# The last three pairs of a pipelined graph-network kernel written out in an order of their own

**Profile.** How to read it: one execution, slowest core, us unless ns; L and a number is a source line. 1 busy time by engine, 2 the same in 40 slices (tenths; PEclk the granted TensorE clock), 3 DMA queues, 4 the chain that set the end, 5 groups by cost and what they waited for, 6 DMA issues and landing times. The chain is left out here.

```text
span 472.0 us, 11787 instructions
## 1 busy us (share of the span) xinstructions
PE 455.2 (96%) x3398; PEld 431.1 (91%) x3398; DVE 368.9 (78%) x1231; ACT 282.9 (60%) x584; POOL 307.5 (65%) x526
## 2 busy tenths in 40 slices
PE   8998999999999999999999999999999999999882
PEld 7898999999999999999999999999999999999871
DVE  4887888777788877788887778888777888877652
ACT  2636555667755565775556577555657655566642
POOL 3465666776766776676667666666766666777533
PEclk9999999999999999999999999999999999999997
DMA  7311022121122222112221110221221121111001
GB/s 238 143 44 47 2 68 68 67 70 38 31 68 69 67 67 67 30 36 67 67 67 67 67 34 33 67 67 67 67 67 31 36 68 58 56 35 35 23 23 45
DMA packets 20110, 27.90 MB, mean 59 GB/s; under 512 B 2544, under 2 KB 10992, under 8 KB 20080
## 3 DMA queue, kind: packets, MB, share of 16 engines
q1 hardware_dynamic: 19728, 27.53, 18.0%
q10 hardware_dynamic: 288, 0.00, 0.0%
q0 software_dynamic: 64, 0.00, 0.0%
HBM read 19.14 MB, written 8.39 MB: 58 GB/s over the span
## 5 line engine op out<-in xcount | busy, mean ns | idle before, releaser
L564 ACT ACTIVATE h_relu<-h_pre 128x512 f32<-128x512 f32 x64 | 40.4, 632 | 109.0 <-DVE h_pre L808 108.7
L307 PE MATMUL bank<-w2g_hi,sh_hi 128*128 128x256 f32 x256 | 77.4, 302 | 0.6 <-DVE sh_lo L823 0.6
L1002 POOL TENSOR_TENSOR ln_rstd<-ln_ve,neg_half 128x2 f32<-128x2 f32 x96 | 68.0, 708 | 7.6
L308 PE MATMUL bank<-w2g_lo,sh_hi 128*128 128x256 f32 x256 | 71.6, 280 | 0.0
L309 PE MATMUL bank<-w2g_hi,sh_lo 128*128 128x256 f32 x256 | 71.5, 279 | 0.0
L823 DVE TENSOR_TENSOR sh_lo<-bank,sh_hi 128x512 fp32r<-128x512 f32 x64 | 44.1, 690 | 32.5 <-ACT sh_hi L578 32.0
L1000 POOL TENSOR_TENSOR ln_ve<-ln_mv,eps_row 128x2 f32<-128x2 f32 x64 | 13.1, 204 | 77.5 <-DVE ln_mv L792 77.4
L382 PE MATMUL bank<-s_mat,h_norm 128*128 128x128 f32 x512 | 62.7, 276 | 0.6 <-ACT h_norm L571 0.6
L382 PEld LDWEIGHTS bank<-s_mat,h_norm 128*128 128x128 f32 x512 | 59.8, 192 | 0.9 <-ACT h_norm L571 0.8
L307 PE MATMUL bank<-w1T_hi,sx_hi 128*128 128x512 f32 x128 | 51.1, 400 | 0.6 <-DVE sx_lo L800 0.5
L307 PEld LDWEIGHTS bank<-w2g_hi,sh_hi 128*128 128x128 f32 x256 | 48.0, 188 | 2.9 <-issue 0.7
(11 more groups left out here) (103 smaller groups left out, 1298.5 us busy)
## 6 DMA issues: line engine op xcount, KB each, us to landing
x_in<-in_x_dram SPq DMA_DIRECT2D x32, 256.0 KB, 2.8
out_dram<-y SPq DMA_DIRECT2D x32, 256.0 KB, 2.1
adj_in<-in_adj_dram SPq DMA_DIRECT2D x32, 128.0 KB, 2.8
adjT<-in_adj_dram SPq DMA_DIRECT2D x32, 128.0 KB, 2.7
w1T<-in_L_gnn_W_dram SPq DMA_DIRECT2D x2, 256.0 KB, 4.4
w2T<-in_L_gnn_W_dram SPq DMA_DIRECT2D x1, 512.0 KB, 7.8
b_rows<-in_L_gnn_b_dram SPq DMA_DIRECT2D x1, 256.0 KB, 6.7
wq_nat<-in_L_gnn_Wq_w_dram SPq DMA_DIRECT2D x1, 256.0 KB, 5.8
```

What stands on the lines that cost most here:

```text
L307: pe.matmul(psum, hi, r_hi, start=start, stop=False)
L308: pe.matmul(psum, hi, r_lo, start=False, stop=False)
L1002: pool.tensor_tensor(rstd[:, :], ve[:, :], neg_half[:, :], ALU.pow).then_inc(rstd_done, 1)
```

**Old kernel.**

| | us |
|---|---|
| median of three runs | 475.01 (473.38 to 476.51) |
| the profiled execution, its own time | 473.76 |
| its span in the profile | 472.0 |
| PE busy | 455.2 (96%) |
| PE weight loads busy | 431.1 (91%) |
| VectorE busy | 368.9 (78%) |
| ScalarE busy | 282.9 (60%) |
| GpSimd busy | 307.5 (65%) |

**Reference program.**

```python
def hypergraph_conv(x, adj, W, b):        # H = (adj != 0), w = adj[:, 0, :]
    m = Be[:, :, None] * einsum('nce,nch->neh', H, einsum('ncd,hd->nch', x, W))
    return Dn[:, :, None] * einsum('nce,neh->nch', H, m) + b
...
h = layer_norm(relu(hypergraph_conv(x, adj, W1, b1)), gamma, beta)
x = layernorm(x + (hypergraph_conv(h, adj, W2, b2) + x))
query, keyt, value = x @ Wq.T + bq, x @ Wk.T + bk, x @ Wv.T + bv
weight = adj * exp(einsum('bqd,bkd->bqk', query, keyt))
weight = weight / sum(weight, axis=2, keepdims=True)
x = layernorm(x + einsum('bqk,bkd->bqd', weight, value))
```

**Patch.** The iterations after 31, and the order of iteration 32 and later on every engine, are replaced by one written-out order for the last pairs (k = 31). x1_bv, x1T, x1T_hi, x1T_lo, zT and y_pre get two buffers each (by the parity of the pair), and waits on them look two pairs back. Pair 30's transpose, z and scores, and graph 0 of S h of pair 31, use `b_first`; the scores of pair 31 are in `b_attn` (graph 0) and `b_first` (graph 1). Values, scores, exponential, weighing, attention, sums, layer norm and store of pair 31 are done graph by graph, with semaphores of their own; the weighing and the final normalisation of pair 31 are on VectorE, and its layer norm takes mean and rstd as they are, without a shift of its own. In the head the Wv split moves up on VectorE, ahead of the second convolution of pair 0, the sx split of pair 1 moves up on ScalarE and VectorE, and the residual of pair 1 moves up on GpSimd. `attention` on PE also waits for `y_pre_ready` of the pair before, in every pair.

```diff
-        x1_bv = sb("x1_bv", [P, G, D])
-        x1T = sb("x1T", [P, DC, G, C])
-        x1T_hi = sb("x1T_hi", [P, DC, G, C], F32R)
-        x1T_lo = sb("x1T_lo", [P, DC, G, C], F32R)
-        zT = sb("zT", [P, DC, G, C])
+        x1_bv = sb("x1_bv", [P, 2, G, D])
+        x1T = sb("x1T", [P, 2, DC, G, C])
+        x1T_hi = sb("x1T_hi", [P, 2, DC, G, C], F32R)
+        x1T_lo = sb("x1T_lo", [P, 2, DC, G, C], F32R)
+        zT = sb("zT", [P, 2, DC, G, C])
...
-        y_pre = sb("y_pre", [P, G, D])
+        y_pre = sb("y_pre", [P, 2, G, D])
...
+
+        def has_own_bank(p):
+            return isinstance(p.lap, int) and p.number == PAIRS - 2
+
+        def attn_bank(p):
+
+            return b_first if has_own_bank(p) else b_attn
+
+        last_score_bank = (b_attn, b_first)
+
+        def sh_bank(p, g):
+            return b_first if isinstance(p.lap, int) and p.number == PAIRS - 1 and g == 0 else b_conv2[g]
...
-            over_pairs(sp, iteration, start=1)
+            over_pairs(sp, iteration, start=1, end=PAIRS + LAG - 1)
+            for g in range(G):
+                sp.wait_ge(last_y_done, g + 1)
+                sp.dma_start(out[PAIRS - 1][:, g, :], y[:, (PAIRS - 1) % Y_RING, g, :]).then_inc(y_stored[(PAIRS - 1) % Y_RING], 16)
             for slot in range(Y_RING):
-                sp.wait_ge(y_stored[slot], 16 * (PAIRS // Y_RING))
+                sp.wait_ge(y_stored[slot], 16 * (PAIRS // Y_RING) + (16 if slot == (PAIRS - 1) % Y_RING else 0))
...
             def sh(p, g):
                 if p.exists():
                     wait(pe, h_ready[g], p.number + 1)
-                    wait(pe, u_ready[g], p.back(1).number + 1)
+                    if sh_bank(p, g) is b_conv2[g]:
+                        wait(pe, u_ready[g], p.back(1).number + 1)
+                    else:
+                        wait(pe, sx_lo_ready, PAIRS)
                     for hc in range(HC):
-                        last = pe.matmul(b_conv2[g][:, hc * C:(hc + 1) * C], h_norm[:, g, hc * P:(hc + 1) * P],
+                        last = pe.matmul(sh_bank(p, g)[:, hc * C:(hc + 1) * C], h_norm[:, g, hc * P:(hc + 1) * P],
                                          s_mat[:, p.slot, g, 0:C], start=True, stop=True)
                     last.then_inc(shT_done[g], 1)
...
                 if p.exists():
                     wait(pe, sh_hi_ready[g], p.number + 1)
                     wait(pe, sh_lo_ready[g], p.number + 1)
+                    if sh_bank(p, g) is not b_conv2[g]:
+                        wait(pe, u_ready[g], p.back(1).number + 1)
...
             def x1_transposed(p):
                 if p.exists():
                     wait(pe, x1_ready, p.number + 1)
-                    wait(pe, exp_done, p.back(1).number + 1)
+                    if has_own_bank(p):
+                        wait(pe, sh_lo_ready[0], PAIRS)
+                    else:
+                        wait(pe, exp_done, p.back(1 if attn_bank(p.back(1)) is b_attn else 2).number + 1)
                     for dc in range(DC):
                         for g in range(G):
-                            last = pe.transpose(b_attn[:, (dc * G + g) * C:(dc * G + g + 1) * C],
+                            last = pe.transpose(attn_bank(p)[:, (dc * G + g) * C:(dc * G + g + 1) * C],
                                                 x1[:, g, dc * P:(dc + 1) * P], ident[:, :])
                     last.then_inc(x1T_done, 1)
...
-            def attention(p):
+            def attention(p, first_ahead=FIRST_AHEAD):
                 if p.exists():
                     wait(pe, val_copied, p.number + 1)
                     wait(pe, pT_ready, p.number + 1)
                     for g in range(G):
-                        wait(pe, pre1_done[g], p.back(-FIRST_AHEAD).clamped + 1)
+                        wait(pe, pre1_done[g], p.back(-first_ahead).clamped + 1)
+                        wait(pe, y_pre_ready[g], p.back(1).number + 1)
                         last = pe.matmul(b_att[g][:, 0:D + 2], pT[:, g, :], val[:, g, :], start=True, stop=True)
                     last.then_inc(att_done, 1)
+
+            def last_values(p, g):
+                wait(pe, x1T_hi_ready, p.number + 1)
+                wait(pe, x1T_lo_ready, p.number + 1)
+                wait(pe, val_copied, p.back(1).number + 1)
+                for dc in range(DC):
+                    last = three_passes(b_val[g][:, 0:D + 2], x1T_hi[:, p.slot % 2, dc, g, :], x1T_lo[:, p.slot % 2, dc, g, :],
+                                        wvT_hi[:, dc, :], wvT_lo[:, dc, :], dc == 0, dc == DC - 1)
+                last.then_inc(last_val_done, 1)
+
+            def last_scores(p, g):
+                wait(pe, x1T_copied, p.number + 1)
+                wait(pe, zT_ready, p.number + 1)
+                wait(pe, exp_done, p.back(1).number + 1)
+                for dc in range(DC):
+                    last = pe.matmul(last_score_bank[g][:, 0:C], zT[:, p.slot % 2, dc, g, :], x1T[:, p.slot % 2, dc, g, :],
+                                     start=(dc == 0), stop=(dc == DC - 1))
+                last.then_inc(last_scores_done, 1)
+
+            def last_attention(p):
+                for g in range(G):
+                    wait(pe, y_pre_ready[g], p.back(1).number + 1)
+                    pe.wait_ge(last_val_copied, g + 1)
+                    pe.wait_ge(last_pT_ready, g + 1)
+                    pe.matmul(b_att[g][:, 0:D + 2], pT[:, g, :], val[:, g, :], start=True,
+                              stop=True).then_inc(last_att_done, 1)
...
-            over_pairs(pe, iteration, start=4)
+            over_pairs(pe, iteration, start=4, end=PAIRS)
+
+            k = PAIRS - 1
+            out1(pair(k), 1, att_behind=ATT_BEHIND + 1)
+            x1_transposed(pair(k - 2))
+            out1(pair(k), 0, att_behind=ATT_BEHIND + 1)
+            sh(pair(k - 1), 1)
+            sh(pair(k - 1), 0)
+            attention(pair(k - 3), first_ahead=FIRST_AHEAD + 1)
+            z_transposed(pair(k - 2))
+            out2(pair(k - 1), 1)
+            sh(pair(k), 1)
+            sh(pair(k), 0)
+            out2(pair(k - 1), 0)
+            out2(pair(k), 1)
+            out2(pair(k), 0)
+            x1_transposed(pair(k - 1))
+            values(pair(k - 2))
+            scores(pair(k - 2))
+            z_transposed(pair(k - 1))
+            x1_transposed(pair(k))
+            attention(pair(k - 2))
+            values(pair(k - 1))
+            scores(pair(k - 1))
+            z_transposed(pair(k))
+            attention(pair(k - 1))
+            for g in range(G):
+                last_values(pair(k), g)
+                last_scores(pair(k), g)
+            last_attention(pair(k))
...
             def split_x1T(p):
                 if p.exists():
-                    wait(act, zT_done, p.back(1).number + 1)
-                    wait(act, val_done, p.back(1).number + 1)
+                    wait(act, zT_done, p.back(2).number + 1)
+                    wait(act, val_done, p.back(2).number + 1)
                     wait(act, x1T_done, p.number + 1)
-                    act.activation(x1T_hi[:, :, :, :], b_attn[:, :].rearrange("p (c g n) -> p c g n", c=DC, g=G),
+                    act.activation(x1T_hi[:, p.slot % 2], attn_bank(p)[:, :].rearrange("p (c g n) -> p c g n", c=DC, g=G),
...
+            def last_exponential(p, g):
+                wait(act, pT_ready, p.back(1).number + 1)
+                act.wait_ge(last_r_ready, g + 1)
+                act.wait_ge(last_scores_done, g + 1)
+                act.activation(e_mat[:, g, :], last_score_bank[g][:, 0:C], ACT.Exp,
+                               bias=r_bias[:, g:g + 1]).then_inc(last_exp_done, 1)
+
+            def last_copy_values(p, g):
+                wait(act, att_done, p.back(1).number + 1)
+                act.wait_ge(last_r_ready, g + 1)
+                act.wait_ge(last_val_done, g + 1)
+                act.activation(val[:, g, 0:D], b_val[g][:, 0:D], ACT.Copy).then_inc(last_val_copied, 1)
...
             relu(pair(0), 1)
+            split_sx(pair(1))
             relu(pair(0), 0)
-            split_sx(pair(1))
...
-            over_pairs(act, iteration, start=4, end=PAIRS + 2)
-
-            exponential(pair(PAIRS - 2))
-            copy_values(pair(PAIRS - 2))
-            split_x1T(pair(PAIRS - 1))
-            copy_x1T(pair(PAIRS - 1))
-            normalise_y(pair(PAIRS - 3))
-            copy_zT(pair(PAIRS - 1))
-            iteration(pair(PAIRS + 3))
-            iteration(pair(PAIRS + 4))
+            over_pairs(act, iteration, start=4, end=PAIRS)
+
+            k = PAIRS - 1
+            normalise_h(pair(k - 1), 1)
+            normalise_h(pair(k - 1), 0)
+            exponential(pair(k - 3))
+            copy_values(pair(k - 3))
+            split_x1T(pair(k - 2))
+            relu(pair(k), 1)
+            copy_x1T(pair(k - 2))
+            relu(pair(k), 0)
+            split_sh(pair(k - 1), 1)
+            split_sh(pair(k - 1), 0)
+            normalise_y(pair(k - 4))
```

(248 more changed lines are left out.)

15 lines of the change are left out of this document (8 added, 7 removed).

**Effect.** About level: a run takes 0.38% more time than it did.

The median of 20 executions of the changed kernel is 475.81 us (474.47 to 477.43); the kernel before, 20 executions beside it, has 474.59 us (473.14 to 476.51). The ratio is 1.0038, 95% interval 1.0027 to 1.0049: slightly slower, by 1.2 us between the medians, where 6.5 us less were forecast.

A forecast was written before the change was run, and what follows sets the result against it. PE was taken to bound the kernel, gapless in the middle, so only the ends could gain: 4 (tail) + 1.5 (end chain) + 1 (head) = 6.5 us, 475.0 - 6.5 = 468.5 us, range 465.0 to 472.0.

The forecast's parts named there:

- end chain: After the last attention starts: half of exponential, weighing and attention overlaps the other graph, shift falls away, rstd runs twice; gain 1.5 us.
- counter-case: Strongest opposing case: PE waits in the new order for crowded VectorE or GpSimd; gaps of 6 to 8 us, ending at 476 us.
- the moved Wv split takes work off VectorE just ahead of the first x1T split, 1 us back: Head, 30 to 40 us: PE idles 1.57 us while VectorE is busy 9.86 of 10; moving the split returns 1 us.
- 4 of the 5 us of PE's idle time back: Tail, up to 463 us: work of pairs 29 and 30 behind pair 31's chains fills 4 of 5.0 us idle.
- late rstd or split: Tail: denser VectorE, ScalarE and GpSimd make one of these late, opening a new gap; so not all 5 us return.
- Middle: PE has no gap, 120.00 us busy of 120.00: second buffers give nothing, the wait added ahead of each attention costs little.

**Why the prediction was wrong.**

The forecast was 468.5 us: 4 us back from PE's waits in the tail, 1.5 from the end chain, 1 from the head. Measured were 475.81 us against 474.59, ratio 1.0038 (1.0027 to 1.0049), outside its range of 465.0 to 472.0.

**The main cause.** Two places in the new order put other work ahead of a u that PE waits for, one in the head and one in the tail; they used up what the end chain and the rest of the new head gave. With both put right (Wv split back to its old place, and in the tail u of pair 30 computed ahead of the attention sums of pair 28) and all the rest of the change kept, the kernel took 472.63 us, ratio 0.996 (0.9941 to 0.9979) to the kernel before, so 3 to 4 us less than the changed one. That is still only 2 us better than before the change, where 6.5 were forecast; most of what is missing is the 4 us of the tail. Even with both places put right PE idled 4.03 us between the last node matrix and the end of the last scores, where it idled 3.55 before the change. The forecast's own counter-case, new gaps of 6 to 8 us that eat the gain and an end at 476 us, came nearest: the new gaps were 2.0, 2.2 and 1.9 us. But it had a crowded engine in mind, and for the 2.0 and the 2.2 it was the order on VectorE, in the head together with GpSimd's op beside it. Behind the 1.9 lies the layer norm's chain.

**Head: the step "the moved Wv split takes work off VectorE just ahead of the first x1T split, 1 us back" failed.** Only the place it left was looked at, not the place it went to. There it stands ahead of u of pair 0, which frees the bank of S h of pair 1, and PE waited 2.0 us for it. The split's length alone does not make that wait. The residual of pair 1 had been moved too, and with it a GpSimd op of 1.29 us fell beside VectorE's shift of h, which took 1.29 us and not 0.16, and the next beside the small op of the split, 1.23 us and not 0.15. With the residual alone put back, and the split left early, both ops were short again, PE did not wait for u, and the kernel took 473.63 us, ratio 0.9986. With the split alone put back it took 474.05 us, ratio 0.9986, though the shift was still slow. Each undone singly cures it; so it takes both.

The start of pair 4's node matrix marks the end of the head. In traces with the same amount of lower clock before it: 54.8 us with the new head (56.0 in a second trace, where PE idled 1.3 us more in the first 20 us), 53.4 with the old one, 52.4 with either half of the new one. So the forecast gain of 1 us is there for either half, and both together lose 1.4 us. It isn't the split's alone: with the split back in its old place and the residual moved, PE's wait of 1.6 us for x1T was gone too. GpSimd's ops stood elsewhere by then: with the head put back VectorE's normalisation of x1 ran beside the residual and took 2.50 us, and the small op of the split ran beside GpSimd's value bias and took 1.24; with the residual moved they took 1.41 and 0.15. So a part of the 9.86 us that VectorE was busy between 30 and 40 us, which the forecast read as work, was ops held up. The Trainium skill, SBUF — State Buffer, section Who interferes with whom, says that a VectorE instruction with two SBUF inputs contends with a GpSimd instruction that reads SBUF; by its section Summary: rules for kernel authors, the second of such a pair to issue is blocked until the first finishes. The trace agrees: the shift reads two SBUF tiles, and it ended at 28.26 us where GpSimd's op ended at 28.24.

**Tail: the step "4 of the 5 us of PE's idle time back" failed; nothing came back.** Of these 5 us, 1.5 lay behind the last scores, where no other matmuls are left to fill them; 3.55 lay ahead. The waits it named (1.7, 1.1 and 1.0 us) did vanish, and others took their place: 2.2 us for u of pair 30 before S h of pair 31, 1.9 us for x1 of the last two pairs. From pair 31's node matrix, the last one, to the end of the last scores PE idled 4.96 us, before the change 3.55. The forecast had a "late rstd or split" opening one new gap of about 1 us. The 2.2 us one is VectorE's order, with pair 30's u behind work of pair 28: the second convolution's matmuls were done at 440.6 us, but VectorE ran the attention sums of pair 28 and their statistics first, and began u at 442.20. With u moved ahead of them the wait became 1.2 us for h_norm. That wait holds the same collision as in the head, as the shift took 1.13 us beside a GpSimd op of 1.29. The 1.9 us for x1 stayed in every run. By the trace it isn't a crowded VectorE: ahead of each of the two transposes VectorE itself idled, 1.25 and 1.26 us, for GpSimd's rstd. From the last u of pair 30 (449.16) over statistics, rstd and normalisation to its transpose (452.51) it is a chain of 3.35 us, and the new order gave PE work for 2.3 of them. That is read from the trace; no run changed it.

**End chain: right.** Forecast 1.5 us, counted from the start of the last attention: that was 8.8 us before the end of the span, and the last one of the changed kernel (graph 1) is 7.3 us before it, with the two rstd in a row as forecast. Counted from the end of the last scores, it went from 10.5 to 8.6 us, 1.9 less: the other 0.4 lies between the last scores and that attention, where PE waited 1.7 us for val before the change, a wait that the forecast had put under the tail.

**Middle: right.** It took 372.2 us between the node matrices of pair 4 and of pair 31 in both kernels, so the added wait in each attention and the second buffers cost and gave nothing that shows.

**Clock: not in the forecast.** In the kernel before's profile the granted clock was 1.00 up to the last matmul. In the changed kernel's it was 0.50 between 32 and 34 us and again about 0.5 between 444 and 446, the lower of the two levels, 1.2 GHz. Two things are mixed here. In the head it isn't the change's doing: with the whole head put back, and with PE busy all through 20 to 30 us, the mean clock of that stretch was 0.83 as well. The kernel before very likely has it too in some executions: of 44 others, 25 had a mean clock of 0.989 or 0.990 and a median span of 473.6 us, 19 had 0.991 to 0.995 and 471.9, and the profiled one (0.993, 472.0) is like the second kind. So about 1.1 of the 2.5 us by which the head is longer in the changed kernel's trace (53.4 us to that mark with the head put back, 52.3 in the kernel before) belong to it. In the tail the fall came after the 2.2 us wait in two of five traces that had that wait, and in neither of the two where it was 1.2 us. From pair 31's node matrix to the end, a trace with it takes 48.6 us, one without it and with the same waits 47.0, the kernel before 47.5. So in these traces the new tail gains 0.5 us or loses 1.1, by whether the clock falls. With the head's 1.4 us of loss that gives 0.9 to 2.5, and 1.2 were measured between the medians; with the old head and the new tail the kernel took 475.06 us, ratio 1.0021 (1.0005 to 1.0037). That the wait brings on the fall in the tail is suggested by those seven traces, not shown. The other executions have a mean clock alone: 0.987 and 0.988 in the two traces with both falls, 0.991 or 0.992 in those with the head's only. It was 0.989 or less in 21 of 54 executions with the 2.2 us wait and in 1 of 20 with 1.2. That points the same way, but in the changed kernel the spans of the two groups hardly differ (medians 474.05 and 473.9 us), so what the fall costs over many executions isn't shown. The Trainium skill, TensorE: Matmul & The Clock Gate, section What's actually happening, gives 1.2 and 2.4 GHz as the two states of the clock gate; the stretches at 0.50 and 1.00 agree.

**What to carry to other kernels.**

When an op is moved, read the place it goes to as carefully as the one it leaves: which op stands right behind it, and who waits for that. In a hand-written drain, order a side engine's work by which result the bottleneck engine takes next; a bank to be freed counts as such a result. Two moves that each gain can lose together when the engines they touch hold each other up, so try them singly. A side engine's busy share can hold such waiting: an op of two elements that shows over 1 us is a sign of it.

**What the runs showed of the hardware that was not expected.**

A VectorE op of two elements a row with both inputs in SBUF took 0.16 us alone and 1.29 us beside a GpSimd op on 128x512 that had begun 0.02 us earlier; the GpSimd op kept its 1.29 us. The other way round, a residual of 1.28 us on GpSimd took 1.60 when it was issued behind VectorE's 0.68 us split.

The granted clock fell to its lower level for some 3.4 us (by the mean clock of slices of 2 us) in the head in all seven traces of the changed kernel and its variants. In two of them it fell after PE's 2.0 us wait for u. In the other five it fell between 25.2 and 27.0 us, with PE idle for at most 0.2 us in the ten before it, and what went ahead was a run of matmuls one column wide (bias products, from 23 to 25.5 us). The kernel before has these too (23.5 to 25.8 us), and its profile shows no fall. What brings it on is not shown.
